# A two-layer gated cross-attention kernel: the value product of layer 1 in one piece per head pair, ahead of the even head's turn

## The diff under test

Layer 1's chunks per turn become all eight in the even turn and none in the odd one, and the call moves ahead of `turn_probs`. The last group's product, behind the loop, is unchanged.

```diff
 L0 = Layer("l0", 4, 32, (range(0, 2), range(2, 4), range(4, 6), range(6, 8)))
-L1 = Layer("l1", 2, 64, (range(0, 4), range(4, 8)))
+L1 = Layer("l1", 2, 64, (range(0, 8), range(0)))
...
                 for t in range(HEADS):
                     if t % 2 == 0 and t // 2 + 1 < PAIRS:
                         scores1(t // 2 + 1)
+                    if t >= L1.side:
+                        weigh_values(L1, t // L1.side - 1, L1.chunks[t % L1.side])
                     turn_probs(L1, t)
                     if t < L1.side:
                         for unit in FILL[t]:
                             fill(L1, unit)
                     else:
-                        weigh_values(L1, t // L1.side - 1, L1.chunks[t % L1.side])
                         for unit in MIDST[t] + LATE[t]:
                             if bank_of(L1, unit) == "t":
                                 former["t"] = copied(L1, t, 0)
                             fill(L1, unit)
```

## The computation

```python
q = _split_heads(queries @ Wq.T, N_HEAD, D_KEY)
k = _split_heads(keys @ Wk.T, N_HEAD, D_KEY)
v = _split_heads(values @ Wv.T, N_HEAD, D_VALUE)
scores = jnp.einsum('bhqd,bhkd->bhqk', q, k) * D_MODEL ** (-0.5) + attn_bias
weights = jax.nn.softmax(scores, axis=-1)
out = jnp.einsum('bhqk,bhkd->bhqd', weights, v)
return out @ Wp.T
```

## Where the time went without the edit

| | |
|---|---|
| Median of 3 runs | 193.1 us (193.07 to 210.95) |
| Profiled execution, own time | 192.83 us |
| Its span, on the slowest core | 191.0 us (cores 187.8 to 191.0) |
| TensorE matmul busy | 175.1 us (92%) |
| VectorE busy | 142.7 us (75%) |
| ScalarE busy | 120.6 us (63%) |
| GpSimd busy | 59.8 us (31%) |
| Chain of waits, share of the span | PE 52%, DVE 18%, SPq 11%, DMA 9%, ACT 3% |

### One profiled run, no edit

How to read it: one execution, slowest core, us unless ns; L and a number is a source line. 1 busy time by engine, 2 the same in 40 slices (tenths; PEclk the granted TensorE clock), 3 DMA queues, 4 the chain that set the end, 5 groups by cost and what they waited for, 6 DMA issues and landing times.

```text
span 191.0 us, 4232 instructions; the slowest of 8 cores (187.8 to 191.0 us)
## 1 busy us (share of the span) xinstructions
PE 175.1 (92%) x1653; PEld 143.5 (75%) x1654; DVE 142.7 (75%) x321; ACT 120.6 (63%) x212; POOL 59.8 (31%) x70
## 2 busy tenths in 40 slices
PE   7468999999898999999999999999999998987793
PEld 7236887777676789888887888878788877885682
DVE  3037899979699987884869788766687896395993
ACT  5343869999966056369465776747667696176430
POOL 8009560000857920000004633426224555200000
PEclk9969999999999999999999999999999999999999
DMA  4883979989979600000000000000003200000000
GB/s 121 172 243 84 208 179 207 208 201 293 310 238 266 264 7 0 0 0 3 2 0 5 0 0 3 0 0 5 0 0 129 94 2 3 0 3 0 0 3 27
DMA packets 5251, 15.68 MB, mean 82 GB/s; under 512 B 1008, under 2 KB 2032, under 8 KB 4336
## 3 DMA queue, kind: packets, MB, share of 16 engines
q1 hardware_dynamic: 4800, 15.21, 29.0%
q10 hardware_dynamic: 432, 0.20, 0.5%
HBM read 11.09 MB, written 0.13 MB: 59 GB/s over the span
## 4 chain that ended last, share of the span: by engine, by line
PE 52%; DVE 18%; SPq 11%; DMA 9%; issue 4%; ACT 3%; POOL 2%; DVEq 0%; POOLq 0%; ACTq 0%
SPq L373 10%; PE ps_j L538 7%; PE ps_t L549 7%; PE ps_t L555 7%; PE ps_s L614 7%; PE ps_o L665 6%; DMA t_wk<-wk_dram 5%; DMA t_ctxT<-ctxT_dram 5%; PE ps_s L538 3%; PE ps_j L549 2%; PE ps_t L806 2%; PE ps_s L711 2%; PE ps_s L831 2%; PE ps_o L538 2%; POOL t_wk_lo L417 1%
## 5 line engine op out<-in xcount | busy, mean ns | idle before, releaser
L892 ACT ACTIVATE t_probs<-t_probs,t_negmax 128x1024 f32<-128x1024 f32 x32 | 37.0, 1155 | 8.2 <-DVE t_negmax L1137 8.1
L904 ACT ACTIVATE t_pt<-ps_t 128x512 f32<-128x512 f32 x43 | 24.0, 597 | 12.2 <-PE ps_t L555 12.0
L555 PE MATMUL ps_t<-t_ident,t_probs 128*128 128x128 f32 x216 | 29.9, 276 | 0.8 <-DVE t_pt L1157 0.8
L555 PEld LDWEIGHTS ps_t<-t_ident,t_probs 128*128 128x128 f32 x216 | 24.3, 140 | 6.7 <-issue 3.1
L665 PE MATMUL ps_o<-t_pt,t_v 128*64 128x128 f32 (+1 forms) x416 | 23.1, 279 | 0.9 <-DVE t_attn L1171 0.9
L1137 DVE CUSTOM_DVE_ANT_0 t_probs<-ps_s,t_mask_bias 128x1024 f32<-128x1024 f32 x16 | 19.4, 1219 | 2.3 <-PE ps_s L598 2.2
L665 PEld LDWEIGHTS ps_o<-t_pt,t_v 128*64 128x64 f32 (+1 forms) x416 | 16.5, 124 | 5.3 <-issue 4.2
L484 POOL TENSOR_TENSOR t_w_fp<-t_w_fp,t_wblk 128x512 bf16<-128x512 bf16 x12 | 12.7, 1059 | 24.6 <-DVE t_w_fp L1390 24.6
L1137 DVE CUSTOM_DVE_ANT_0 t_probs<-ps_s,t_fside 128x1024 f32<-128x1024 f32 x16 | 19.4, 1215 | 0.4 <-PE ps_s L614 0.4
L457 POOL TENSOR_SCALAR t_rec_wide<-t_rec 128x128 f32<-128x128 f32 x12 | 4.1, 344 | 44.1 <-DVE t_rec L1148 27.8
L727 PE MATMUL ps_t<-t_clock 128*128 128x128 bf16 x214 | 14.2, 233 | 2.8 <-POOL t_clock L397 1.0
(11 more groups left out here) (253 smaller groups left out, 434.0 us busy)
## 6 DMA issues: line engine op xcount, KB each, us to landing
t_w_raw<-w_ff_dram SPq DMA_DIRECT2D x3, 1024.0 KB, 12.1
t_k<-t_k_hi SPq DMA_DIRECT2D x16, 128.0 KB, 2.4
t_k<-t_k_lo SPq DMA_DIRECT2D x16, 128.0 KB, 2.4
t_wk<-wk_dram SPq DMA_DIRECT2D x1, 1024.0 KB, 9.4
t_wq<-wq_dram SPq DMA_DIRECT2D x1, 1024.0 KB, 11.2
t_wv<-wv_dram SPq DMA_DIRECT2D x1, 1024.0 KB, 14.4
t_wp<-wp_dram SPq DMA_DIRECT2D x1, 1024.0 KB, 7.0
t_ctxT<-ctxT_dram SPq DMA_DIRECT2D x2, 256.0 KB, 4.4
```

The costliest lines, as they stand in the source:

```text
L555: mm = pe.transpose(bank[:, i * P:(i + 1) * P], piece, eye)
L892: act.activation(probs[:, t % NB, :], probs[:, t % NB, :], ACT.Exp, scale=-1.0, bias=negmax[:, n, t:t + 1], accum_out=den[:, n, t:t + 1]). ...
L904: act.activation(pt[:, g % 2, t % L.side, chunks, :].rearrange("p c q -> p (c q)"), turn_bank(L, t, half)[0], ACT.Copy).then_inc(s["copyac ...
```

## Forecast, written ahead of the run

TensorE was taken to have no idle time in layer 1's turns 2 to 13, then to wait for VectorE. Waits of 1.4, 2.5 and 4.4 us sum to 8.3, 193.1 to 201.4 us; predicted 201.0, range 196.8 to 204.5.

## Measured

Run time went up by 6.8%.

The changed kernel took 206.15 us (median of 4 runs, 205.61 to 206.23) against 193.1 us for the kernel before: a ratio of 1.0676, 95% interval 1.0640 to 1.0712. That is 13.0 us more. In some executions the cores of one die run at a lower clock, and such runs (here one of the kernel before, 210.95 us) are in none of the ratios. The profiled execution has a span of 204.4 us on its slowest core (200.7 to 204.4 us).

The account below looks back on a forecast made before the run.

Parts of the forecast that it names:

- No arithmetic is saved and three kinds of wait open: Layer 1 attention: the change only takes away value chunks that covered other engines' work, exposing three waits, 8.3 us in sum.
- Nine waits for the bank that ScalarE copies out: Turns 2 to 10: value projections wait some 0.28 us for ScalarE to copy out the first half turn, 2.5 us.
- Four waits of about 0.35 us for the attention tile of the pair before: Turns 4, 6, 8 and 10: the value product waits for VectorE's tile, finished behind the keys' low half, 1.4 us.
- The tail (turns 12 to 15): Turn 12 back two blocks (2.05 us) and waiting (0.7), turn 14 behind the wait (1.0), turn 15's copy uncovered (0.7): 4.4 us.
- The mechanism of the tail: VectorE's chain from turn 12's square (151.35) through quantization to the attention tile (158.02) releases TensorE, which idles 0.95 us.
- The way to the other side: Product ends a turn earlier, VectorE and ScalarE run ahead, short waits close: about 195 us; within 2% was given 0.10.

## Review

### Why the prediction was wrong: the direction and the kinds of wait were right, the sizes were not, and the clock had no price

The main cause: the value product was put ahead of the even head's turn (the pass of the loop in which TensorE transposes that head's probabilities), and there TensorE waits for results that the turn and the product used to cover. With the blocks of four chunks moved ahead of every turn and the grouping left as it was, the ratio was 1.0555; with all eight chunks in the even turn but behind it, 1.0102 (1.0011 to 1.0194); with both, 1.0676. The forecast was 201.0 us with a range of 196.8 to 204.5; 206.15 us was measured. Slower by over 2% was given 0.88.

- **No arithmetic is saved and three kinds of wait open.** Right. TensorE's matmuls are the same 1,653, its busy time went from 175.1 to 177.6 us, 1.6 of this by the lower clock in turn 14, and the span grew by 13.4 us.
- **Nine waits for the bank that ScalarE copies out, 2.5 us.** Right: 2.7 us in nine waits of 0.25 to 0.31 us.
- **Four waits of about 0.35 us for the attention tile of the pair before, 1.4 us.** Mis-sized. Turns 6, 8 and 10 waited 0.40 us each, but turn 4 waited 1.29. The price was read from turn 8 and used for all four. Turn 4 of the kernel before would not have shown it either: the tile (the pair's weighed values, which VectorE must take out before the next product may be written) ended 0.45 us behind the scores there. What was missed is the turn ahead. Turn 3 lost its four chunks, 1.02 us, and VectorE, busy with the block scales of the weights, works through to the tile for 6.3 us before and after. So the tile came 1.18 us behind the scores. With four chunks in each turn, ahead of it, the wait of turn 4 was 0.39 us. The term was 2.5 us. With the tile taken one turn earlier on VectorE these waits vanished, and with that of turn 12 and a part of turn 14's the ratio fell from 1.0676 to 1.0334.
- **The tail (turns 12 to 15), 4.4 us.** This is the step that failed most. Three things the sum left out or priced too low. Turn 12 was given 0.7 us for the tile and waited 1.28. With the change from turn 12 on alone it waited 0.79: the other half microsecond comes, as in turn 4, from the chunks that turn 11 lost. Two projections, which had no term, lost the cover of the value chunks for their own bank: 0.62 us in turn 13 (for ScalarE's copy of the values) and, ahead of the tail, 0.55 us in turn 11 (for VectorE's low half of the keys). And the clock: the prediction said it was full and gave its fall no price. TensorE idled 2.80 us in turn 14, and the product behind it took 3.60 us at a granted clock of 0.50 on the slowest core, in place of 1.97. The waits of turns 12 to 15 add 1.28 + 0.62 + 1.85 + 1.20 = 5.0 us by the trace, the clock up to 1.6, in all 6.6 in place of 4.4.
- **The mechanism of the tail, the chain from ScalarE's square through VectorE's quantization to the tile.** Right. The square of turn 12 moved behind two blocks, VectorE stood idle for 3.28 us until it came, and the tile of turn 14 ended at 167.67. With the change from turn 12 on alone the wait of turn 14 was again 2.81 us; with the change up to turn 11 alone it was 0.73. Its size came out by luck. Counted from the start of turn 12's scores (147.45 before, 154.37 after), the tile of turn 14 came 2.73 us later, and 2.05 + 0.7 = 2.75 was forecast. But the wait of turn 12 was half a microsecond longer than forecast, and the chain from VectorE's step behind the square to the tile took 6.04 us (161.63 to 167.67) in place of 6.67 (151.35 to 158.02), mainly since its first step took 0.69 us and not 1.55. Along this chain the forecast of the tail lacked the wait for the copy of turn 14 (0.36 us) and the lower clock (1.6 us), which is most of the miss there.
- **The way to the other side, VectorE and ScalarE running ahead and closing the short waits, about 195 us.** It did not happen. VectorE does have the slack, but takes it as idle time in front of ScalarE's results (3.28 us in turn 12), since its own order puts the tile behind the keys and the quantization.

The waits were forecast as 8.3 us; the trace shows 10.7 (5.7 up to turn 11 and 5.0 behind it) and 1.6 of the clock. By measurement the change up to turn 11 alone costs 3.0% (5.8 us) and from turn 12 on alone 2.7% (5.2 us); of the 2.0 us between their sum and the whole, the 0.5 us of turn 12 are in neither half, and the rest is not assigned; the intervals of about 1 us on each half could hold it.

With 44 unused matmuls in the wait of turn 14 the product took 1.97 us on all eight cores, so idleness made the clock fall. In the profiled execution of the changed kernel each of the five cores with the fall lost 1.3 to 1.6 us up to the last product. An estimate from this: with each core's loss taken off its span, the slowest would end at 202.8 us and not 204.4. The kernel's time with the unused matmuls, a ratio of 1.0594 (1.0490 to 1.0697), agrees but is too uncertain to confirm it.

The Trainium skill says in "TensorE: Matmul & The Clock Gate", Part 1, that the array runs at either 1.2 or 2.4 GHz, set by how busy it has lately been. The trace agrees: the granted clock is 0.50 or 1.00 in every full microsecond of that stretch but those in which it changes.

### What to carry to other kernels

In an engine that never waits, each block covers somebody's latency: before moving one, list for each neighbour which result it needs and when that ends, in every turn of the loop and not in a typical one, because the other engines' side work differs from turn to turn. Ask also what the turn ahead loses: where the other engine works without a pause, a shorter turn brings the wait nearer by just as much (here 1.18 us in place of 0.45). All eight chunks behind the even turn cost 1.0%; blocks of four ahead of the turns cost 5.6%. When a forecast wait on TensorE grows to those seen here (2.42 and 2.80 us, behind which five or six of eight cores ran slower), price the work behind it at the lower clock as well, and look first whether the consumer that frees the buffer can be moved earlier in its own engine's order, which here took back about half of the loss.

### What the runs showed of the hardware

The clock's answer to one and the same wait differs from core to core and from run to run. After 2.80 us of idle time five of eight cores, 0 to 4, ran the next product slower (2.67 to 3.60 us in place of 1.97) and three did not. With the change from turn 12 on alone, and 2.80 us again, it was cores 1 and 4 to 7 (3.00 to 3.68 us); on the slowest of them the clock stayed low longer, and from that product to the last one it took 7.98 us, where the other four took 7.0 and the three without a fall 5.4. After 2.42 us, with blocks of four chunks ahead of the turns, six cores lost 1.4 to 1.6 us. After 1.99 us, with the tile taken earlier, one core of eight did (2.77 us for the product). After the 0.95 us of the kernel before no fall shows in the stretch.

VectorE's first step of the quantization took 0.69 us alone but, in turn 13 of the changed kernel, 1.34 us at 164.74, where GpSimd's 1.06 us on the same tile, from 164.48, overlapped it:

```profile
164.48 1.06 POOL L480 TENSOR_TENSOR t_w_raw<-t_w_raw,t_wblk 128x512 f32<-128x512 f32 x1
...
164.74 1.34 DVE L1394 SCALAR_TENSOR_TENSOR t_w_raw<-t_w_square,t_w_raw 128x512 f32<-128x512 bf16 x1 [0.22 <-ACT t_w_square L1036]
```

The Trainium skill says in "SBUF — State Buffer", section "SBUF: two separate sides", that a GpSimd instruction that reads SBUF and a VectorE instruction with two inputs from SBUF exclude each other for a whole instruction. These rows fit that; no run here was made to test it.
